# Graph network on one core: eighteen dense tiles, three-part sums in the first pass, chunks counted in pairs

### What does this kernel compute?

```python
def _gcn_conv(x, W, b, src, dst, n):
    x = x @ W
    ...
    msg = x[src_f] * norm[:, None]
    out = jax.ops.segment_sum(msg, dst_f, num_segments=n)
    return out + b
...
h = jnp.maximum(_layernorm(x, axis=-1), 0.0)
x = x + _L0_gnn_ref(h, ...)          # two _gcn_conv: passes 1 and 2
h = jnp.maximum(_layernorm(x, axis=-1), 0.0)
x = x + _L1_gnn_ref(h, edge_index, edge_weight, edge_attr_64, ...)
# in it: msg = xf[src] * W;  agg_sum = segment_sum(msg, dst)    (pass 3)
```

### What does the change do?

- Tiles are eleven groups apart in place of thirteen, and there are eighteen: pass 1 has 14 dense tiles and 110 slots, pass 2 has 18 and 82. The matrices built go from 448 chunks to 504.
- The first table's three bf16 parts, which the dense products already use, are also stored in DRAM. From slot 14 of pass 1 on, the window sums gather them and take twelve bf16 matmuls in place of four f32 ones (eight in the trace).
- A chunk's code is node-major (node x 50 + block, not block x 12 + node), so a node is 50 neighbouring columns. Two chunks are counted together in 23 node columns in three PSUM banks, with the node that they share summed in PSUM. There is one such place, so a pair waits until the pair before it was copied.
- Some smaller settings of the schedule move with this.

```diff
-TILE_STEP, TILES = 13, 16
+TILE_STEP, TILES = 11, 18
-FIRST_BUILD = 12
+FIRST_BUILD = 10
+FIRST_REST = 8
+SPLIT_FROM = 14
-HIGH = 25
+HIGH = 50
+PAIR_COLS = 24
+BANK_COLS = 8
-EDGE_SLOTS = 6
+EDGE_SLOTS = 5
...
-        at = [0] + [FIRST_BUILD + (slots - 3 - FIRST_BUILD) * i // (last - 1) for i in range(last)]
+        at = [0] + [FIRST_BUILD + (slots - FIRST_REST - FIRST_BUILD) * i // (last - 1) for i in range(last)]
...
-        update_slots(plan, last_group, add_slots, 1.8, slots - 2)
+        update_slots(plan, last_group, add_slots, 1.5, slots - 2)
...
-        def chunk_banks(m):
-            return ps_count[:, m % 2 * 2:m % 2 * 2 + 2, 0:HIGH * SPAN]
+        def pair_columns(first, n):
+            return ps_banks[:, 0:PAIR_COLS // BANK_COLS, :].rearrange("p t e -> p (t e)").rearrange(
+                "p (c b) -> p c b", c=PAIR_COLS)[:, first:first + n, 0:HIGH]
...
+            def store_parts(i):
+                sp.wait_ge(parts_ready, 2 * (i + 1))
+                sp.dma_start(table_1_parts[i * BP * P:(i + 1) * BP * P, :].rearrange("(b p) f -> p b f", p=P),
+                             table_parts[:, i * BP:(i + 1) * BP, :, :].rearrange("p b t f -> p b (t f)")
+                             ).then_inc(parts_stored, 16)
...
+                        if c == 1 and n == SPLIT_FROM:
+                            pool.wait_ge(parts_stored, 16 * PARTS)
+                        rows = table_1_parts if c == 1 and in_parts(c, n) else table[c]
                         for k in range(CHUNKS):
-                            gather(c, n % SLOTS, rows_of(c, n % SLOTS, k), src_idx[:, g, k:k + 1])
+                            gather(rows, n % SLOTS, rows_of(in_parts(c, n), n % SLOTS, k), src_idx[:, g, k:k + 1])
...
-                act.wait_ge(chunk_counted, m + 1)
+                act.wait_ge(chunk_counted, m - m % 2 + 2)
                 wait(act, chunk_copied, m)
-                nc.scalar.copy(
-                    adjacency[:, b, :, bass.ds(at, n)].rearrange("p (t b) n -> p t b n", t=2),
-                    chunk_banks(m).rearrange("p t (b n) -> p t b n", n=SPAN)[:, :, :, 0:n]
-                ).then_inc(chunk_copied, 1)
+                nc.scalar.copy(adjacency[:, b, :, bass.ds(at, n)],
+                               pair_columns(m % 2 * (SPAN - 1), n).rearrange("p n b -> p b n")
+                               ).then_inc(chunk_copied, 1)
...
-            def count_chunk(m, tile, q):
-                pe.wait_ge(chunk_onehot, m + 1)
+            def count_pair(m, tile, q):
...
-                wait(pe, chunk_copied, m - 1)
-                for half in range(2):
-                    last = mm(chunk_banks(m)[:, half, :], left(m),
-                              code_onehot[:, m % CODE_SETS, half * HIGH * SPAN:(half + 1) * HIGH * SPAN],
-                              start=True, stop=(q == 0))
-                for half in range(2) if q else ():
-                    shared = code_onehot[:, (m - 1) % CODE_SETS, half * HIGH * SPAN:(half + 1) * HIGH * SPAN]
-                    last = mm(chunk_banks(m)[:, half, :].rearrange("p (b n) -> p b n", n=SPAN)[:, :, 0], left(m - 1),
-                              shared.rearrange("p (b n) -> p b n", n=SPAN)[:, :, SPAN - 1], start=False, stop=True)
-                last.then_inc(chunk_counted, 1)
+                def count(n, span, at, start, stop):
+                    code = code_onehot[:, n % CODE_SETS, span[0] * HIGH:span[1] * HIGH]
+                    return mm(pair_columns(at, span[1] - span[0]), left(n),
+                              code.rearrange("p (n b) -> p n b", b=HIGH), start=start, stop=stop,
+                              skip_group_check=True)
+                pe.wait_ge(chunk_onehot, m + 2)
+                wait(pe, chunk_copied, m)
+                cut, own = BANK_COLS, SPAN - 1
+                count(m, (0, cut), 0, True, q == 0)
+                if q:
+                    count(m - 1, (own, SPAN), 0, False, True)
+                count(m, (cut, SPAN), cut, True, False)
+                count(m + 1, (0, 2 * cut - own), own, False, True)
+                count(m + 1, (2 * cut - own, SPAN), 2 * cut, True, True).then_inc(chunk_counted, 2)
...
-                        counted = plan.onehots.get(n - 1, [])
+                        counted = plan.onehots.get(n - 1, [])[::2]
...
                         sum_window(c, n)
                         for chunk in counted[0:1]:
-                            count_chunk(*chunk)
+                            count_pair(*chunk)
                         for q in packs[0:1]:
                             pack(q)
                         for piece in pieces[:third]:
                             multiply(c, *piece)
-                        for chunk in counted[1:2]:
-                            count_chunk(*chunk)
                         for piece in pieces[third:2 * third]:
                             multiply(c, *piece)
-                        for chunk in counted[2:]:
-                            count_chunk(*chunk)
+                        for chunk in counted[1:2]:
+                            count_pair(*chunk)
                         for q in packs[1:]:
                             pack(q)
                         for piece in pieces[2 * third:]:
                             multiply(c, *piece)
+                        for chunk in counted[2:]:
+                            count_pair(*chunk)
                         nodes_at(n)
```

More of the change, by code:

```diff
@@ L111, in gnn_kernel @@
     QUADS = -(-NB // 4)
-    CODES = 2 * HIGH * SPAN
+    CODES = HIGH * SPAN
     HALF_SPAN = SPAN // 2
-    HALVES = (0, TILES // 2 + 1, TILES)
+    FRONT = TILES // 2 + 1
     assert F == P and NG == 2 * HALF == SLOTS * ITERS and NB == PARTS * BP and ITERS % 2 == 0
     assert HALF <= P and H == HM * P and N % P and N < PAD_NODE - ACC and NG % SUPERS == 0
-    assert PG % PIECE == 0 and TILE_STEP * TILES == NG and HALVES[1] * TILE_STEP * CHUNKS <= 512 and PT % CHUNKS == 0 and R == 64 and NT <= 512
-    assert NB <= 2 * HIGH and HIGH * SPAN <= 512 and N - 1 + COLS <= ACC and 2 * P < TAIL < GROUP
+    assert PG % PIECE == 0 and TILE_STEP * TILES <= NG and max(FRONT * SC, NC - FRONT * SC) <= 512 and PT % CHUNKS == 0 and R == 64 and NT <= 512
+    assert NB <= HIGH and HIGH <= WINDOW and 2 * SPAN - 1 <= PAIR_COLS and TILE_CHUNKS % 2 == 0 and N - 1 + COLS <= ACC and 2 * P < TAIL < GROUP
     def first_group(tile):
@@ L146, in place_build @@
     def place_build(plan, number, start, slots):
-        for i, part in enumerate(spread(TILE_CHUNKS, slots)):
-            plan.onehots[start + i] = [(number * TILE_CHUNKS + q, BUILT[number], q) for q in part]
+        for i, part in enumerate(spread(TILE_CHUNKS // 2, slots)):
+            plan.onehots[start + i] = [(number * TILE_CHUNKS + q, BUILT[number], q)
+                                       for pair in part for q in (2 * pair, 2 * pair + 1)]
     def place_product(plan, order, start, slots):
@@ L273, in gnn_kernel @@
                                          F32 if c != 2 else BF16, kind="Internal").ap() for c in (1, 2, 3)]
+        table_1_parts = nc.dram_tensor("node_table_1_parts", [NB * P, THREE * F], BF16, kind="Internal").ap()
         x_mid = nc.dram_tensor("x_mid", [NB * P, F], F32, kind="Internal").ap()
@@ L344, in gnn_kernel @@
         early.close()
-        adjacency = sb("adjacency", [P, 2, 2 * HIGH, COLS], BF16)
+        adjacency = sb("adjacency", [P, 2, HIGH, COLS], BF16)
         table_parts = sb("table_parts", [P, NB, 3, F], BF16)
@@ L372, in gnn_kernel @@
         ring_parts = sb("ring_parts", [P, SLOTS, CHUNKS, THREE * F], BF16)
-        ring = ring_parts[:].rearrange("p s k f -> p (s k f)").bitcast(F32)[:, 0:SLOTS * CHUNKS * F].rearrange(
-            "p (s k f) -> p s k f", s=SLOTS, k=CHUNKS)
+        ring = ring_parts[:].rearrange("p s k f -> p s (k f)").bitcast(F32)[:, :, 0:CHUNKS * F].rearrange(
+            "p s (k f) -> p s k f", k=CHUNKS)
         iota_b = sb("iota_b", [P, CHUNKS, WINDOW], BF16)
@@ L561, in gnn_kernel @@
         table_stored = sem("table_stored")
+        parts_stored = sem("parts_stored")
         row_stored = [sem(f"row_stored_{b}") for b in range(SETS)]
@@ L615, in rows_gathered, with in_parts, rows_of @@
             return 16 * CHUNKS * (before + n // SLOTS + 1)
-        def rows_of(c, s, k):
-            return ring_parts[:, s, k, :] if c == 2 else ring[:, s, k, :]
+        def in_parts(c, n):
+            return c == 2 or c == 1 and n >= SPLIT_FROM
+        def rows_of(parts, s, k):
+            return ring_parts[:, s, k, :] if parts else ring[:, s, k, :]
         def sweep(eng, body):
@@ L630, in spread_banks @@
         def spread_banks():
-            for t, n, bank in ((HALVES[0], HALVES[1] - HALVES[0], ps_product), (HALVES[1], HALVES[2] - HALVES[1], ps_node)):
-                yield slice(t * SC, (t + n) * SC), slice(t, t + n), slice(t * TILE_STEP, (t + n) * TILE_STEP), bank[:, 0:n * SC]
```

(43 more changed lines are left out.)

4 lines of the change are left out of this document (2 added, 2 removed).

### What does the profiler show before the change?

How to read it: one execution, slowest core, us unless ns; L and a number is a source line. 1 busy time by engine, 2 the same in 40 slices (tenths; PEclk the granted TensorE clock), 3 DMA queues, 4 the chain that set the end, 5 groups by cost and what they waited for, 6 DMA issues and landing times.

```text
span 1908.9 us, 36514 instructions
## 1 busy us (share of the span) xinstructions
PE 1416.3 (74%) x12042; PEld 1176.8 (62%) x12042; DVE 849.7 (45%) x3005; ACT 664.8 (35%) x1849; POOL 1110.0 (58%) x1150
## 2 busy tenths in 40 slices
PE   3247788787878777886678767777777479787886
PEld 1236667776767666775567657666766346565655
DVE  4854344545444454445044335434433424444544
ACT  3645445554445545443133124322321011111111
POOL 7666656665555665553666656556556465555653
PEclk9856899988988988887789899989989577788877
DMA  3223345443445433546556646665764523243322
GB/s 103 81 62 116 82 126 147 135 131 97 122 131 145 134 108 97 145 129 166 157 152 180 192 126 180 191 165 139 191 167 107 122 62 83 64 96 92 94 65 55
DMA packets 248262, 235.43 MB, mean 123 GB/s; under 512 B 137443, under 2 KB 207512, under 8 KB 247173
## 3 DMA queue, kind: packets, MB, share of 16 engines
q1 hardware_dynamic: 206853, 148.54, 28.0%
q0 software_dynamic: 41216, 84.48, 17.1%
HBM read 173.22 MB, written 59.68 MB: 122 GB/s over the span
## 4 chain that ended last, share of the span: by engine, by line
PE 43%; another core or an unknown queue 21%; DVE 13%; issue 11%; ACT 8%; ACTq 2%; DMA 1%; DVEq 1%; SPq 1%; POOL 0%
PE ps_product L2077 13%; PE ps_banks L2034 4%; PE ps_pack L2051 4%; PE ps_banks L2011 3%; ACT adjacency L1188 3%; PE ps_banks L2120 3%; PE ps_banks L2039 2%; ACT packed_T L1231 2%; PE ps_banks L2216 2%; PE ps_pack L2208 2%; PE ps_banks L2227 2%; PE ps_product L2208 2%; DVE code_onehot L1578 1%; ACTq L1225 1%
## 5 line engine op out<-in xcount | busy, mean ns | idle before, releaser
L1029 POOL DMA_INDIRECT ring_parts<-node_table,src_idx x880 | 852.4, 969 | 589.5 <-issue 273.1
L2077 PE MATMUL ps_product<-adjacency,table_parts 128*128 128x232 bf16 x4116 | 553.8, 283 | 87.8 <-issue 51.0
L2077 PEld LDWEIGHTS ps_product<-adjacency,table_parts 128*128 128x128 bf16 x4116 | 413.2, 107 | 136.0 <-issue 70.8
L1188 ACT CAST adjacency<-ps_banks 128x550 f32 x448 | 298.9, 667 | 428.6 <-remote 192.6
L1231 ACT COPY packed_T<-ps_pack 67x64 f32 x832 | 173.9, 209 | 379.7 <-remote 170.2
L1029 POOL DMA_INDIRECT ring_parts<-node_table,packed_src x216 | 204.4, 946 | 165.1 <-issue 67.2
L2034 PE MATMUL ps_banks<-code_onehot,lo_onehot 128*128 128x300 bf16 x896 | 215.8, 327 | 90.3 <-issue 46.6
L2051 PE MATMUL ps_pack<-pack_onehot,edge_in 128*67 128x64 f32 x1664 | 166.1, 242 | 64.9 <-issue 28.7
L2051 PEld LDWEIGHTS ps_pack<-pack_onehot,edge_in 128*67 128x67 f32 x1664 | 139.6, 155 | 77.4 <-issue 75.5
L2011 PE MATMUL ps_banks<-onehot,ring_parts 128*128 128x64 f32 x992 | 151.3, 302 | 23.6 <-issue 20.1
L2034 PEld LDWEIGHTS ps_banks<-code_onehot,lo_onehot 128*128 128x128 bf16 x896 | 91.6, 125 | 117.9 <-issue 95.6
(11 more groups left out here) (281 smaller groups left out, 1583.7 us busy)
## 6 DMA issues: line engine op xcount, KB each, us to landing
kept_tiles<-adjacency SPq DMA_DIRECT2D x84, 406.0 KB
adjacency<-kept_tiles SPq DMA_DIRECT2D x84, 406.0 KB
edge_in<-in_edge_attr_dram SPq DMA_DIRECT2D x207, 128.0 KB
ring_parts<-node_table,src_idx POOLq DMA_INDIRECT x880
packed_attr<-packed_T SPq DMA_DIRECT2D x8, 864.0 KB
adjacency<-packed_attr SPq DMA_DIRECT2D x6, 1152.0 KB
node_table<-row_space SPq DMA_DIRECT2D x49, 96.0 KB
table_parts<-node_table SPq DMA_DIRECT2D x7, 672.0 KB
```

The source lines that it names most:

```text
L1029: gps.indirect_dma_start(to, None, table[c], bass.IndirectOffsetOnAxis(index, 0)).then_inc(gathered[s], 16)
L1188: nc.scalar.copy(adjacency[:, b, :, bass.ds(at, n)].rearrange("p (t b) n -> p t b n", t=2), chunk_banks(m).rearrange("p t (b n) -> p t b n ...
L2077: product = mm(ps_product[:, 0:COLS], table_parts[:, k, part, :], adjacency[:, buffer_of(c, tile), k, :], start=(k == 0 and part == 0), st ...
```

### How fast was the old version?

| | before |
|---|---|
| time, median of 3 runs (lowest to highest) | 1894.47 us (1893.7 to 1914.3) |
| the profiled execution: its time / its span | 1910.67 us / 1908.9 us |
| granted TensorE clock, mean | 0.85 |
| TensorE matmul busy | 1416.3 us, 74% |
| TensorE weight load busy | 1176.8 us, 62% |
| VectorE busy | 849.7 us, 45% |
| ScalarE busy | 664.8 us, 35% |
| GpSimd busy | 1110.0 us, 58% |
| gathers of passes 1 and 2: first and last start | 81.6 us, 1511.1 us |

### What was predicted before the run?

The prediction took TensorE's work to bound both passes: window sums -74 and -9, products +79, counting -54 sum to -58 us. It took -53 us in all, most in the first pass, giving 1842 us, range 1795 to 1890.

### Did it help?

Change in run time: -3.1%.

The changed kernel takes 1841.04 us (median of 10 runs, 1832.23 to 1850.75) against 1900.39 us of the kernel before in 10 runs: 0.969 of it, with a 95% interval of 0.966 to 0.973. The medians differ by 59 us. The profiled executions span 1837.5 us for 1908.9 us, 71 us apart, because the one of the kernel before took 1910.67 us, above its median.

What follows compares the result with a forecast made beforehand.

Steps and rivals of the forecast that it cites:

- The premise: Both passes: TensorE sets the pace where the change acts, 81% busy in a typical first-pass stretch, so its work is summed.
- the 58 us of that sum: Both passes: TensorE's window sums, dense products and counting together change by -58 us.
- about 1 us of gap for each slot that goes: Both passes: the 28 slots that go take gaps of about 1 us each along, expected to be roughly given back.
- The products, +79 us: Dense products: two more tiles in each pass add 588 matmuls of 0.135 us, +79 us.
- The counting, -54 us: Chunk counting on TensorE: 252 pairs at 1.1 us take 277 us for 331, -54 us.
- the wait for the single place in PSUM: Counting: a pair has one PSUM place and waits for both copies before it, 0.67 us each, offsetting the slots' gaps.
- The window sums, -83 us: Window sums on TensorE: first pass 77 us for 151, -74, with 96 bf16 slots; second pass 82 slots for 96, -9.
- The way to the slower side: First pass: TensorE sits out both copies at half of 210 pairs, adding 140 us, time 1976 us; chance of slower 0.09.

### Why the total was right and the reasons were not

**The main cause.** The kernel got 3.1% faster because pass 2 has 18 dense tiles and 82 slots in place of 16 and 96: it fell from 626.1 to 565.0 us, while pass 1 stayed (821.5 and 822.5 us). In every kernel run, pass 2 went by the number of tiles. With sixteen it took 626 to 632 us, whether places, pairs, sums or update spacing were old or new (three executions); with eighteen 565 to 575 us (eight executions). Two more tiles alone, though, made the kernel slower, 1.031 of before: pass 1 grew to 952.9 us. The rest of the change only pays that back:

| eighteen tiles, pass 1 | us |
|---|---|
| old counting, f32 sums | 952.9 |
| old counting, bf16 sums | 929.0 |
| same, second chunk counted right after the first | 867.1 |
| old matmuls at all the new places, bf16 sums | 824.4 |
| pairs (the change), f32 sums | 858.3 |
| pairs, bf16 sums: the changed kernel, two executions | 822.5, 832.9 |
| for comparison, sixteen tiles: kernel before | 821.5 |
| sixteen tiles, new places alone | 846.9 |
| sixteen tiles, pairs and bf16 sums | 820.6 |

**The premise.** The prediction took TensorE's work to set the pace of both passes and so read time off the sum of its work. In passes 1 and 2 together TensorE was busy 55 us less, near the 58 us of that sum. But in pass 1 it was busy 44 us less and idle 45 us more, and nothing came of it. With pairs and bf16 sums at sixteen tiles it was busy 71 us less and idle 70 us more. TensorE waited in pass 1 for copies and one-hots, and what its matmuls saved went into those waits.

**Where the gain lies.** The prediction put most of it in the first pass and let the second gain only product work. It was the other way round. In pass 2 TensorE is busy 442.1 us for 453.8 with 294 more product matmuls, and idle 122.9 us for 172.3. The idle time is the larger part of the gain, 49 us for 14 slots; the prediction had about 1 us of gap for each slot that goes, and expected to give it back. 32 of the 49 us stood ahead of product matmuls (70.9 us before, 38.4 after). A slot there takes 6.9 us for 6.5, so 14 fewer slots outweigh fuller ones. GpSimd's floor falls too: its gathers start 1.25 us apart where nothing holds them (599.41, 600.65 and 601.90 us in the changed kernel), four a slot, which makes 480 us for 96 slots and 410 us for 82. Which of these sets the length of pass 2 was not tested.

**The products, +79 us.** This term was mis-sized. The prediction charged 588 matmuls their mean busy time of 0.135 us, and that mean holds the latency at the end of each run of matmuls and the stretches of lower clock. The changed kernel's TensorE timeline has both lengths of run, in a stretch with a granted clock of 1.00:

```profile
601.48 1.95 PE L2106 MATMUL ps_product<-adjacency,table_parts 128*128 128x232 bf16 x18
...
604.59 1.06 PE L2106 MATMUL ps_product<-adjacency,table_parts 128*128 128x232 bf16 x9
```

Nine more matmuls take 0.89 us, 0.099 us each. The Trainium skill, page "TensorE: Matmul & The Clock Gate", section "Back-to-back issue gap", gives N/2.4 + 2.5 ns for the gap of an isolated matmul at the full clock, 99 ns for 232 columns. For streams of weight loads and matmuls, which these runs are, the Trainium skill says there that the formula counts too much at large N and too little at small N, and gives 81 ns at 128 columns and 131 ns at 512. The 99 ns of this trace lie between the two and agree with the formula as well. 588 matmuls at the measured 0.099 us are 58 us, an estimate for that clock. The measured group did not grow at all, 553.8 us before and 552.7 us after, and the likely reason is longer runs: in 200 to 780 us the timeline shows some 5 product matmuls a run before and 12 after, and one takes 0.145 us on average before and 0.121 us after. With the old counting at the old places the same 4704 matmuls took 595.4 us, at the new places 554.3 us.

**The counting, -54 us.** The difference came out by luck, since both of its terms were too high. The prediction added two rows, 215.8 and 115.2 us, of matmuls that follow each other and whose records overlap; taken together, the counting matmuls of the kernel before keep TensorE busy 257.7 us and not 331. Those of the changed kernel take 204.2 us, 0.81 us a pair, where the prediction had 1.1 us and 277. At the same places, and with the same 420 chunks, the pairs save less: with the old eight matmuls TensorE was busy 619.9 us in pass 1, with the pairs 581.9 and 592.8 us. And it was idle 204.5 us with the old ones and 240.6 and 240.1 us with the pairs, so the pairs gain no time. The prediction had named the wait for the single place in PSUM, but set it only against the gaps of the slots that go, not against this term. That wait is the likely reason: in 200 to 780 us TensorE waited 51.9 us for copies with two places and 92.5 us with one. It is not shown alone, since the pair's matmuls and its code layout came with it, a pair also waits for both of its one-hots (6.3 us for 1.8), and the granted clock was lower (0.83 and 0.84 for 0.86). The Trainium skill, page "Perfetto Trace Analysis", section "Matmuls", advises that independent groups of matmuls rotate through PSUM banks, so that the copy out of one overlaps the next; the waits of 51.9 and 92.5 us agree with it.

**What was not in the prediction at all** is where in a slot the chunks are counted. I read the moved lines of the slot's loop as a detail. At eighteen tiles they, with the dealing out in twos and ScalarE's order of copies, are worth 105 us of pass 1 (929.0 to 824.4 us, same matmuls), more than any term of the sum. A slot has 4.3 chunks for 3.1 there, and at the old places TensorE's weight loads waited 106.0 us for VectorE's one-hots, at the new ones 29.4 us. At sixteen tiles the same edit cost 25 us of pass 1, and the kernel took 1.010 of before. That the ring of eight one-hots is what makes the difference is read from these waits; another ring size was not tried.

**The window sums, -83 us.** The bf16 sums were on the path, at less than their busy time. For the switch to bf16 the prediction had 57 us. With f32 sums put back TensorE was busy 54 to 65 us more in pass 1, so the busy time was right, but pass 1 took 858.3 us, only 25 to 36 us more than in the changed kernel.

**The way to the slower side.** The prediction priced TensorE's waits for copies at 140 us, if it sat out both copies (1.33 us) at half of the pairs, and thought that unlikely. It is nearly what happened: in 200 to 880 us it waited 89 times, 1.2 us each, with some 185 pairs counted there, 104.7 us in all for 26.4 before. They did not lengthen pass 1 against the kernel before, because TensorE's busy time and its other waits fell by as much. With each copy cut from 667 to 413 ns these waits fell to 71.9 us, and pass 1 by 21 to 31 us, so the copy's length is a large part of what they cost.

The forecast of 1842 us met 1841 us by luck, because errors cancelled: a first pass that was to shrink and did not, and a second pass that was to stay and lost 61 us. Pass 3 is 11 us shorter in the profile; it took 376 to 380 us in the three executions with sixteen tiles and 364 to 374 us in the eight with eighteen, with the same instructions. Why is open.

### What carries over to other kernels?

Price added work by what one more instruction adds to a run of its kind, not by the mean busy time of a group, which holds the end of each run. Do not add rows whose instructions overlap: here two rows of 331 us were 257.7 us of one engine's time. Before busy time saved is read as time saved, ask what the engine waits for in that stage: in the first pass 44 us less work became 45 us more waiting. When a change packs more work into fewer steps of a loop, look first at the order inside a step (and at the depth of its rings, which was not tried here): here the same matmuls at other places made 105 us, and at the old density they cost 25. Cut the trace at the stages first; a total that comes out as forecast says nothing of where it came from.

### What did the runs show of the hardware?

ScalarE's copy out of PSUM takes 667 ns for 550 elements a partition both when it reads 11 neighbouring elements at a time (before) and when the elements it reads one after another lie 64 apart, over two banks (after). An indirect gather of 128 rows occupies GpSimd for the same 0.95 us with rows of 512 bytes as with rows of 768: medians of 944 ns (pass 3) and 946 ns (pass 1 from its parts) in the changed kernel.
